# Five buffers in place of two for the turned context rows of a decoder's second cross-attention

## The diff under test

The turned rows get five buffers with a semaphore each in place of two. The first two keep their places in memory; three are added below them. In the stage's load loop the turned row of a number is issued ahead of the raw row of that number, and waits for earlier scores only from row 5 on. The margins of all five buffers are set to zero at the start of the stage.

```diff
+TURNED = 5
...
                 def _(sp):
                     for b in range(2, B):
+                        if b >= TURNED:
+                            sp.wait_ge(scored, 2 * (b - TURNED + 1))
+                        load_turned(sp, b)
                         if b >= RAWS:
                             sp.wait_ge(used, b - RAWS + 1)
                         load_context(sp, 1, b)
-                        sp.wait_ge(scored, 2 * (b - 1))
-                        load_turned(sp, b)
...
-                        pe.wait_ge(came[b % 2], 16 * (b // 2 + 1))
+                        pe.wait_ge(came[b % TURNED], 16 * (b // TURNED + 1))
                         for i, rows_, j0, j1 in PARTS:
-                            if b < 2 and i == 1:
-                                pe.wait_ge(zeroed, 2)
+                            if b < TURNED and i == 1:
+                                pe.wait_ge(zeroed, TURNED)
...
-                                                              ct[b % 2][:, k * S + j * P + h * WIDE:k * S + j * P + (h + 1) * WIDE],
+                                                              ct[b % TURNED][:, k * S + j * P + h * WIDE:k * S + j * P + (h + 1) * WIDE],
...
-                    for i in range(2):
+                    for i in range(TURNED):
                         nc.vector.memset(ct[i][:, C * S:], 0.0).then_inc(zeroed, 1)
...
-                    dve.wait_ge(zeroed, 4)
+                    dve.wait_ge(zeroed, TURNED + 2)
...
-        came = [nc.alloc_semaphore(name=f"ctx1_turned_row{i}") for i in range(2)]
-        turned_ahead = [sb_at(f"ctx1_ct{i}", [P, CT_ROW], TOP - 4 * CT_ROW * (2 - i)) for i in range(2)]
+        came = [nc.alloc_semaphore(name=f"ctx1_turned_row{i}") for i in range(TURNED)]
+        turned_ahead = [sb_at(f"ctx1_ct{i}", [P, CT_ROW], TOP - 4 * CT_ROW * ((2 - i) % TURNED or TURNED)) for i in range(TURNED)]
...
-            sp.dma_start(turned_ahead[b % 2][:, 0:C * S], turned_rows[b].rearrange("p c s -> p (c s)")).then_inc(came[b % 2], 16)
+            sp.dma_start(turned_ahead[b % TURNED][:, 0:C * S], turned_rows[b].rearrange("p c s -> p (c s)")
+                         ).then_inc(came[b % TURNED], 16)
```

More of the change, by code:

```diff
@@ L2884, in program @@
         context_columns("ctx1", qT, xf, 64.0 ** -0.5, st2, sumsT, qbk, in_bo1, kernel_piece)
-        assert nc.sbuf_base <= TOP - 4 * CT_ROW * 2
+        assert nc.sbuf_base <= TOP - 4 * CT_ROW * TURNED
         st2.close()
```

## The program it belongs to

```python
def _L1_xattn_ref(query, key, value, Wq, bq, Wk, bk, Wv, bv, Wo, bo):
    SCALE = 64 ** (-0.5)
    q = jnp.einsum('bsd,hd->bsh', query, Wq) + bq
    k = jnp.einsum('bsd,hd->bsh', key, Wk) + bk
    v = jnp.einsum('bsd,hd->bsh', value, Wv) + bv
    scores = jnp.einsum('bqh,bkh->bqk', q, k) * SCALE
    attn = jax.nn.softmax(scores, axis=1)
    out = jnp.einsum('bqk,bkh->bqh', attn, v)
    return jnp.einsum('bqh,dh->bqd', out, Wo) + bo
...
x = _layernorm(x + _L1_xattn_ref(x, ctx_1024, ctx_1024, ...), axis=-1)
x = _layernorm(x + _L1_ffn_ref(x, ...), axis=-1)
```

## Baseline

| | before |
|---|---|
| median of 3 runs, us | 986.01 (985.75 to 987.0) |
| the profiled execution: its own time, us | 989.82 |
| the profiled execution: its span, us | 988.0 |
| granted TensorE clock, mean over the span | 0.959 |
| PE busy, us (share of the span) | 903.6 (91%) |
| DVE busy, us (share) | 456.7 (46%) |
| scores and value products of the stage (lines 1531 and 1545), PE busy us | 35.2 and 26.4 |

### One profiled run, no edit

How to read it: one execution, slowest core, us unless ns; L and a number is a source line. 1 busy time by engine, 2 the same in 40 slices (tenths; PEclk the granted TensorE clock), 3 DMA queues, 4 the chain that set the end, 5 groups by cost and what they waited for, 6 DMA issues and landing times. The chain is left out here.

```text
span 988.0 us, 20847 instructions
## 1 busy us (share of the span) xinstructions
PE 903.6 (91%) x8395; PEld 723.9 (73%) x8395; DVE 456.7 (46%) x1036; ACT 331.8 (34%) x846; POOL 249.8 (25%) x306
## 2 busy tenths in 40 slices
PE   5999999989998979999999999998978999979994
PEld 5977776577775633579999998996965568878432
DVE  2973443314443449002333344326256741766576
ACT  2422232234554033102122123224356622222374
POOL 5442111114555206000000000004055601200265
PEclk9999999999999888999999999997969999999996
DMA  9994000245741906329999999931050012982001
GB/s 256 383 319 152 2 2 2 69 131 213 243 169 60 346 5 230 77 78 340 296 317 322 338 326 320 317 123 56 1 159 3 2 60 99 327 270 92 2 17 51
DMA packets 84944, 162.39 MB, mean 164 GB/s; under 512 B 16611, under 2 KB 28404, under 8 KB 80240
## 3 DMA queue, kind: packets, MB, share of 16 engines
q1 hardware_dynamic: 82528, 156.80, 47.6%
q0 software_dynamic: 2320, 4.25, 1.4%
HBM read 129.05 MB, written 31.97 MB: 163 GB/s over the span
## 5 line engine op out<-in xcount | busy, mean ns | idle before, releaser
L2115 PE MATMUL ps<-ffn_h,ffn_w 128*128 128x128 f32 x1280 | 147.2, 275 | 1.2 <-DMA ffn_w<-in_L_ffn_w_dram 1.1
L2115 PEld LDWEIGHTS ps<-ffn_h,ffn_w 128*128 128x128 f32 x1280 | 144.7, 192 | 2.1 <-DMA ffn_w<-in_L_ffn_w_dram 2.1
L2115 PE MATMUL ps<-ffn_xh,ffn_w 128*128 128x128 f32 x640 | 76.7, 279 | 3.8 <-DVE ffn_xh L2186 2.2
L2115 PEld LDWEIGHTS ps<-ffn_xh,ffn_w 128*128 128x128 f32 x640 | 74.7, 195 | 4.9 <-issue 2.9
L2194 DVE TENSOR_SCALAR ffn_h<-ps,tile_bias 128x128 f32<-128x128 f32 x80 | 22.5, 345 | 108.2 <-PE ps L2115 108.2
L2151 ACT ACTIVATE ffn_y<-ffn_y 128x128 f32<-128x128 f32 x80 | 23.7, 298 | 120.7 <-DVE ffn_y L2218 120.7
L2250 POOL TENSOR_TENSOR ffn_gates<-ffn_gates_raw,tile_expert 128x32 f32<-128x32 f32 x20 | 5.0, 252 | 231.8 <-DMA ffn_gates_raw<-expert_rows 165.9
L1420 POOL TENSOR_TENSOR ctx_low<-shelf,ctx_high 128x1024 fp32r<-128x1024 f32 (+2 forms) x24 | 42.9, 1822 | 65.4 <-PE ps L1285 33.7
L2837 POOL TENSOR_TENSOR att_e<-att_e,decay 100x400 f32<-100x400 f32 x32 | 32.7, 1033 | 46.0 <-DVE att_e L2688 46.0
L1531 PE MATMUL ps<-x_qT,ctx_ct 128*64 128x100 f32 x768 | 35.2, 250 | 7.0 <-DMA ctx_ct<-context_turned 4.6
L113 PE MATMUL ps<-ctx_ct,x_qT 128*100 128x210 f32 (+1 forms) x128 | 40.3, 467 | 1.0 <-DVE ctx_ct L1434 0.7
(11 more groups left out here) (462 smaller groups left out, 2096.7 us busy)
## 6 DMA issues: line engine op xcount, KB each, us to landing
ffn_w<-in_L_ffn_w_dram SPq DMA_DIRECT2D x60, 1024.0 KB, 9.2
shelf<-in_ctx_dram SPq DMA_DIRECT2D x12, 1280.0 KB
expert_rows<-nothing SPq DMA_DIRECT2D x1, 14820.0 KB, 50.3
context_turned<-ctx_ct SPq DMA_DIRECT2D x8, 1444.0 KB, 7.8
ctx_ct<-context_turned SPq DMA_DIRECT2D x8, 1444.0 KB, 15.7
ctx_lent<-in_ctx_dram SPq DMA_DIRECT2D x4, 1280.0 KB
x_wo<-in_L_xattn_Wo_dram SPq DMA_DIRECT2D x1, 2048.0 KB, 8.0
x_wv<-in_L_xattn_Wv_dram SPq DMA_DIRECT2D x1, 2048.0 KB, 12.5
```

Source lines behind the costliest of these rows:

```text
L2115: mm = nc.tensor.matmul(acc(n)[:, m, :], w[:, n % SLOTS, k, m * P:(m + 1) * P], rhs, start=k == 0, stop=k == C - 1, skip_group_check=True)
```

## Measured

Run time went down by 0.53%.

| | before | after |
|---|---|---|
| median, us | 986.5 (985.67 to 987.99, 6 runs) | 980.41 (979.16 to 982.65, 6 runs) |
| ratio, with its 95% interval | | 0.9947 (0.9927 to 0.9967) |
| the profiled execution: its span, us | 988.0 | 979.3 |
| second context stage, first scores to the next stage's first product, us | 84.4 (835.79 to 920.16) | 78.1 (833.30 to 911.40) |

The kernel is 6.1 us faster, 0.53%. The stage is 6.3 us shorter. The rest of the difference of the two spans, 2.5 us, lies ahead of the stage, in code that is the same in both: the profiled execution of the kernel before took 989.82 us, 3.3 us above the median.

What follows compares the result with a forecast made beforehand. The prediction took TensorE to set the second context stage's pace; removing its 4.6 us of waits for turned rows, with the 2.5 us of pauses kept, gave 986.0 - 4.6 = 981.4 us, range 978.8 to 983.6.

Steps and rivals of the forecast that it cites:

- The wait that was to go: Second context stage: TensorE held for a turned row five times, 4.6 us in all, 1.8 at most; all should go.
- asking late: Turned-row loads: with two buffers asked for only after scores two rows back; five buffers ask some three rows earlier.
- The rate of the queue: Stage's loads: twelve transfers at 5.7 us each; even then the last turned row lands near 898.6, wanted at 899.7.
- the sum: Whole kernel: 4.6 us of turned-row waits go and everything after the stage moves up, 986.0 to 981.4 us.
- the pauses without a visible cause: Value product on TensorE: three pauses, 2.5 us, left as they are because the same traffic stays.
- The way to the slower side: Second context stage: with the queue full, pauses multiply to 11.2 us in place of 2.5, 990.1 us; slower 0.05.
- VectorE could follow: Second context stage: VectorE idles 13.1 us waiting for scores, so it can keep up with a faster TensorE.

## Looking back

### Why the prediction was right, and where its steps missed

The prediction was 981.4 us, with a range of 978.8 to 983.6; the change measured 980.41 us against 986.5, ratio 0.9947 (0.9927 to 0.9967).

**The main cause.** The prediction took TensorE for the engine that sets the stage's pace. The stage was paced by two of the 16 DMA engines over which a load is spread, each carrying one share. A raw context row's second part, 82 rows of 2 KB, goes to two engines alone, 82 KB to each, on top of 80 KB of the first part and 90 KB of a turned row (1,280 / 16 and 1,444 / 16): 252 KB where the other 14 engines move 170; in the changed kernel, when the last turned row and the last raw row were still landing (893 to 903 us), the 16 engines were busy to 0.12, two of 16. On these two a pair of one raw and one turned row takes 11.2 us; TensorE needs 8.77 us a row. The change put one load less ahead of the last turned row, since each turned row now stands ahead of the raw row of its number and the first of them starts with the stage: the last one landed 62.1 us after the stage's first scores began, in place of 68.4, and the stage, which in both ends 16.0 us after that landing, shrank from 84.4 to 78.1 us. With the 82 rows loaded as 80 and 2, and neither more buffers nor another order, the old kernel took 980.98 us against 987.32 (ratio 0.9926, 0.9900 to 0.9952): the lag of the two shares fell from 7 us to 1.0 or less in the last three turned rows, and no product waited for a turned row.

**The wait that was to go: right in the main.** The prediction summed five waits of TensorE for turned rows, 4.6 us, and let all of them go. They fell to 0.9 us.

**Why the rows came late: wrong.** The prediction laid the wait to asking late, since with two buffers a row can be asked for only when the scores two rows back are done, and expected five buffers to bring the asking three rows forward. With five buffers and the old order, the raw row ahead of the turned row, the kernel took 987.86 us against 987.7 (ratio 1.0007, 0.9990 to 1.0024), with 5.5 us of waits: the last turned row's issue began 1.7 us earlier after the first scores, not three rows, and SyncE was held in it by the full queue. Three buffers with the new order were as fast as five (981.12 against 987.7 us, ratio 0.9926). The third buffer pays, as the traces read, because the first turned row of the stage need not wait for its first scores; with two buffers and the new order no clear gain was left (986.84 us, ratio 0.9984, 0.9963 to 1.0006), in a profiled execution in which the first scores, and with them the queue's start, also fell into a slower stretch of TensorE's clock.

**The rate of the queue: right, and it carried the forecast.** The prediction also reckoned that twelve loads at 5.7 us each might be the queue's own rate, and that the last turned row, eleventh in the new order, would then land 62.8 us after the stage's start (898.6 - 835.8). It landed after 62.1. That this was the binding case, and not a bound on the safe side, it did not say. That the mean of 5.7 us came so close is in part luck: it mixes raw rows, 7.8 us on the two engines, with turned rows, 3.4 us, and what the new order takes from ahead of the last turned row is a raw row. With five buffers the order alone moved that landing from 69.6 to 62.1 us, by 7.5.

**The size: the sum was too small by 1.5 us.** The stage lost 6.3 us, not 4.6. Of the waits 3.7 us went, not 4.6, since TensorE came earlier than reckoned (61.3 us after the stage's first scores, where the sum had 63.9) and met the queue's rate at the last row, with 0.94 us. But the pauses without a visible cause, which were left as they are, went from 2.5 to 1.4 us, in one execution of each kernel. And a wait costs more than its line shows: matmuls follow each other by 0.043 us ((4.34 - 0.25) / 95) but the last one before a wait counts as busy for its 0.25, so each of the five stops that went (eight before, three after) gave back some 0.2 us more, about 1 us by this estimate. Some 0.5 us is not accounted for. The sum that holds is the simpler one: the landing of the last turned row plus 16.0 us, before and after.

**The way to the slower side did not come, but is real.** Pauses were to multiply to 11.2 us under a fuller queue. After the change they were 1.4 us, and 2.0 to 4.2 us in the five other kernels that load raw rows in the stage; 4.2 us was with five buffers and the raw row's 82 rows loaded as 80 and 2, the queue full and its engines evenly loaded. They come with the traffic: without the raw loads there were none. They also fall at fixed places of the program. Counted in matmuls and weight loads from the stage's first scores, all 22 pauses of the seven kernels stand at 765, 1019, 1273, 1529, 1783, 2037, 2293 or 2547, steps of 254 or 256, and the queue of instructions moves packets of 16 KB, 12 or 13 in the stage of each kernel, 13 also in the one without pauses. That a fetch of program code behind the data makes the pauses would fit both; it was not tried.

**VectorE could follow, as predicted.** Its idle time before the scores fell from 13.1 to 6.5 us, and to 3.1 without the raw loads.

### What to carry to other kernels

Before buying depth for a load that comes late, look at when each of its 16 shares lands and how long SyncE stays in the issue: here two shares trailed by 7 us and the issue took 5 to 9 us, the queue was full, more buffers only lengthened it, and the order of the loads in it or the split of a load over its engines was the lever. The remainder of 82 rows, loaded as 80 and 2, won as much in the old kernel (ratio 0.9926) as the new order with more buffers (0.9947), at no cost in memory. Buffers beyond the one that lets the queue start with the stage bought nothing here (three against five).

### What was unexpected of the hardware

A load of 82 partitions uses two engines: its 164 KB took 4.4 us on them, and set the pace of loads of 2.9 MB. Its trace is in the count of records, 19 for a raw row's 32 semaphore steps, and 35 for 48 when it is split into 80 and 2: 16 and 16, and three for the two rows.

After a stop of TensorE of some 2 us its granted clock fell in some executions and not in others. In the kernel with two buffers and the turned row first, scores that followed an idle stretch of 2.17 us took 6.00 us in place of 4.34; within them the clock stood at 0.50, the lower of its two levels (1.2 GHz), as this stretch of that run shows (busy time of PE, PEld, DVE, ACT and POOL with counts, granted clock as a share of 2.4 GHz, DMA share, GB/s):

```profile
893.00:894.00 1.00, 1.00 (x18) 1.00 (x15) 0.40 (x2) 0.00 (x0) 0.00 (x0) 0.50 0.94 396
```

It was back at 1.00 by their end. At the start of the stage an idle stretch of 1.97 us was followed by scores of 4.34 us in the kernel before and of 6.00 us in the same kernel with the 82 rows loaded as 80 and 2. There most of the 1.7 us came back, as the first value product then waited 0.39 us for VectorE in place of 1.53. So a stop near 2 us can cost up to 1.7 us more than its line shows; what decides whether the clock falls these runs do not show.
